# Attention in a four-layer transformer kernel: products and transposes by batch on 64-wide array tiles, projections two pairs ahead

## The diff under test

The second product becomes one product for each batch, whose output goes to that batch's 64 array columns; the transposes are made for each batch on 64 array rows. The projections (and what they need) are made two pairs ahead, the scores one pair ahead. ACT no longer normalises: POOL does it in layers 0 and 2 and VectorE in layer 3. POOL's side sums and key copies stand ahead of the subtractions, and score banks are used in another order.

```diff
-        score_bank = [psS[:, 0, :], psS[:, 1, :], psL[:, :], psQ[:, :]]
+        score_bank = [psQ[:, :], psL[:, :], psS[:, 0, :], psS[:, 1, :]]
 # PE: transposes(i)
-                for half in range(2):
-                    if i:
-                        pe.wait_ge(a_pc, 2 * i - 1 + half)
-                    for j in range(4):
-                        g = 4 * half + j
-                        r = tr(pe, psT[:, half, j * P:(j + 1) * P],
-                               sc[i % 4][:, 2 * g:2 * g + 2, :].rearrange("p h k -> p (h k)"), P)
-                    r.then_inc(a_tr, 1)
+                if i:
+                    pe.wait_ge(a_pc, 2 * i)
+                for j in range(8):
+                    for b in range(2):
+                        q = slice(b * S, (b + 1) * S)
+                        r = nc.tensor.transpose(psT[:, b, j * S:(j + 1) * S],
+                                                sc[i % 4][q, 2 * j:2 * j + 2, :].rearrange("p h k -> p (h k)"), ident[q, q])
+                        if j == 7:
+                            r.then_inc(a_tr, 1)
 # PE: apply_probs(i)
-                    r = mm(o[:, :, 2 * j:2 * j + 2, :], pT[i % 2][:, j, :], vals[i // 2 % 2][:, i % 2, :, 2 * j:2 * j + 2, :],
-                           start=True, stop=True)
+                    hs = slice(2 * j, 2 * j + 2)
+                    for b in range(2):
+                        r = mm(o[b * S:(b + 1) * S, hs, :], pT[i % 2][:, b, j, :], vals[i // 2 % 2][:, i % 2, b, hs, :], start=True, stop=True)
 # PE: attention(a)
-                values(a, 8 * a)
+                values(a, first)
+                scores(first)
+                ln_transposes(first + 1)
+                project(a, first + 1)
                 for c in range(8):
...
-                    scores(cg)
...
                     if c:
                         apply_probs(even)
-                    if c < 7:
-                        ln_transposes(cg + 1)
+                    if c < 6:
+                        ln_transposes(cg + 2)
                     if c:
                         transposes(odd)
+                    if c < 6:
+                        project(a, cg + 2)
                     if c < 7:
-                        project(a, cg + 1)
+                        values(a, cg + 1)
                     if c:
                         if a:
                             cat_transpose(even)
...
                         apply_probs(odd)
                         project_out(a, even)
+                        if a:
+                            cat_transpose(odd)
                     if c < 7:
-                        values(a, cg + 1)
-                    if c and a:
-                        cat_transpose(odd)
-                    transposes(2 * cg)
+                        scores(cg + 1)
...
                     if c:
                         project_out(a, odd)
+                    transposes(2 * cg)
 # ACT: attention(a)
-                    if c < 7:
-                        ln_copy(cg + 1)
+                    if c < 6:
+                        ln_copy(cg + 2)
                     if c:
                         p_copy(odd)
+                    if c < 6:
+                        qk_copy(a, cg + 2)
                     if c < 7:
-                        qk_copy(a, cg + 1)
+                        v_copy(cg + 1)
+                    if c and a:
+                        cat_copy(even)
+                        cat_copy(odd)
...
                     exponent(a, 2 * cg)
-                    if c < 7:
-                        v_copy(cg + 1)
-                    if c and a:
-                        cat_copy(odd)
-                    if c < 6:
-                        normalise_rows(c + 2, cg + 2)
 # POOL: rows_rstd loses its last step (-mean*rstd); normalise_rows is new
+            def normalise_rows(c, cg):
+
+                pool.wait_ge(a_rstd, 2 * cg + 2)
+                pool.wait_ge(a_lnp, cg)
                 for t in range(2):
-                    nc.gpsimd.tensor_scalar(rs[:, t, 2:3], mvA[:, cg % 2, t, 0:1], rs[:, t, 1:2], -1.0, ALU.mult, ALU.mult).then_inc(a_rstd, 1)
+                    last = nc.gpsimd.tensor_scalar(xnA[:, t, :], x[:, c * CH + t * D:c * CH + (t + 1) * D],
+                                                   mvA[:, cg % 2, t, 0:1], rsA[:, cg % 2, t, 1:2], ALU.subtract, ALU.mult)
+                last.then_inc(a_xn, 1)
 # POOL: attention(a)
                     if c < 6:
                         rows_rstd(cg + 2)
-                    subtract(2 * cg)
+                        if a != 2:
+                            normalise_rows(c + 2, cg + 2)
                     if c < 7:
                         if a == 2:
                             side_sum(2 * c + 2)
                         else:
                             key_heads(cg + 1)
-                        if a != 1:
-                            add_bias(c + 1, a)
-                    subtract(2 * cg + 1)
+                    if a != 1:
+                        add_bias(c, a)
+                    subtract(2 * cg)
                     if c < 7 and a == 2:
                         side_sum(2 * c + 3)
+                    subtract(2 * cg + 1)
 # DVE: concat is one operation in layers 2 and 3; attention(a)
-                    if c < 6:
-                        wait_x(c + 2)
-                        a_stats(c + 2, cg + 2)
                     evacuate(a, cg)
+                    if c < 6 and a == 2:
+                        normalise_rows(c + 2, cg + 2)
                     if c:
                         concat(a, even)
                     maximum(2 * cg)
                     maximum(2 * cg + 1)
                     if c:
                         concat(a, odd)
+                    if c < 5:
+                        wait_x(c + 3)
+                        a_stats(c + 3, cg + 3)
+                    if c:
                         residual(a, even)
                         residual(a, odd)
```

More of the change, by code:

```diff
@@ L145, in bass_transformer @@
         mvA = sb("mvA", [P, 2, 2, 2])
-        rsA = sb("rsA", [P, 2, 2, 3])
+        rsA = sb("rsA", [P, 2, 2, 2])
         qT = [sb(f"qT{n}", [P, CH]) for n in range(2)]
@@ L159, in bass_transformer @@
         mx = [sb(f"mx{n}", [P, H]) for n in range(4)]
-        pT = [sb(f"pT{n}", [P, 8, P]) for n in range(2)]
+        pT = [sb(f"pT{n}", [P, 2, 8, S]) for n in range(2)]
         rsum = sb("rsum", [P, 2, H])
@@ L456, in v_product @@
             return psS[r * S:(r + 1) * S, 0, :].rearrange("p (c h d) -> p c h d", c=4, h=H)[:, :, r:H:2, :]
-        score_bank = [psS[:, 0, :], psS[:, 1, :], psL[:, :], psQ[:, :]]
+        score_bank = [psQ[:, :], psL[:, :], psS[:, 0, :], psS[:, 1, :]]
         tail_bank = [psO, psC]
-        OUT = slice(2 * H * 9, 2 * H * 9 + P)
+        OUT = slice(H * 9, H * 9 + P)
         def v_sums(i):
-            return tail_bank[i % 2][:, 0:2 * H * 9].rearrange("p (b h e) -> p b h e", b=2, h=H)
+            return tail_bank[i % 2][:, 0:H * 9].rearrange("p (h e) -> p h e", h=H)
         def staggered(nb, step):
@@ L661, in ln_transposes @@
                 if cg % 8:
-                    pe.wait_ge(a_ev, 4 * (cg - 1) + 3)
+                    pe.wait_ge(a_ev, 4 * max(cg - 2, cg // 8 * 8) + 2)
                 for t in range(2):
@@ L671, in project @@
                 if cg % 8:
-                    pe.wait_ge(a_ev, 4 * (cg - 1) + 4)
+                    pe.wait_ge(a_q, cg)
+                    pe.wait_ge(a_ev, 4 * max(cg - 2, cg // 8 * 8) + 1)
                 mm(psQ[:, 0:CH], w[:, 0, :], lnA[:, :], start=True, stop=True)
@@ L679, in values @@
                 if cg % 8:
-                    pe.wait_ge(a_ev, 4 * (cg - 1) + 1)
+                    pe.wait_ge(a_ev, 4 * (cg - 1) + 3)
                 for n in range(4):
@@ L689, in scores @@
                 n = cg % 2
-                pe.wait_ge(a_km, cg + 1)
+                if cg < 16:
+                    pe.wait_ge(a_km, cg + 1)
                 pe.wait_ge(a_v, cg + 1)
+                pe.wait_ge(a_q, cg + 1 if cg % 8 in (0, 7) else cg + 2)
                 if cg % 8:
@@ L742, in attention @@
             def attention(a):
+                first = 8 * a
                 if a == 0:
@@ L747, in attention @@
                     project(0, 0)
-                values(a, 8 * a)
+                values(a, first)
+                scores(first)
+                ln_transposes(first + 1)
+                project(a, first + 1)
                 for c in range(8):
-                    cg = 8 * a + c
+                    cg = first + c
                     even, odd = 2 * cg - 2, 2 * cg - 1
-                    scores(cg)
[L753 to L757, removed]
                     if c:
                         apply_probs(even)
-                    if c < 7:
-                        ln_transposes(cg + 1)
+                    if c < 6:
+                        ln_transposes(cg + 2)
                     if c:
                         transposes(odd)
+                    if c < 6:
+                        project(a, cg + 2)
```

(99 more changed lines are left out.)

## What the kernel has to compute

```python
x = x + _L0_xattn_ref(_layernorm(x), ctx, ctx, mask, ...)           # masked softmax attention
x = x + _L0_ffn_ref(_layernorm(x), ...)                             # 8 experts, top 1
x = x + _L1_xattn_ref(_layernorm(x), ctx, W, b); x = x + _L1_ffn_ref(_layernorm(x), ...)
x = x + _L2_xattn_ref(_layernorm(x), ctx, Wq, Wkv, Wo, rel_bias)    # scores + relative bias
x = x + _L2_ffn_ref(_layernorm(x), ...)
x = x + _L3_xattn_ref(_layernorm(x), ctx, ctx, side, side, ...)     # scores*scale + attn_mask + 2 side
x = x + _L3_ffn_ref(_layernorm(x), ...)                             # 8 experts, top 2, and shared
# each attention:
scores = einsum('bhqd,bhkd->bhqk', q, k)          # scaled, biased or masked by layer
attn = softmax(scores, axis=-1)
out = einsum('bhqk,bhkd->bhqd', attn, v)          # heads joined, then @ Wo (+ bo)
```

## Baseline

| What | Before |
| --- | --- |
| median of 3 runs | 713.27 us (711.8 to 714.46) |
| profiled execution, its own time | 712.68 us |
| profiled execution, span | 710.9 us |
| PE busy | 584.7 us (82%) |
| PE weight loads busy | 456.3 us (64%) |
| DVE busy | 372.0 us (52%) |
| ACT busy | 315.2 us (44%) |
| POOL busy | 354.5 us (50%) |
| granted clock of PE, mean | 0.832 |
| share of the ending chain | PE 42%, POOL 19%, issue 13%, DVE 11% |

### Profiler output for the unedited kernel

The page is one execution under the profiler, slowest core; times in us unless marked ns, Lnnn a source line. Parts: engine busy times, 40 slices in busy tenths (PEclk is TensorE's granted clock), DMA queues, the critical chain, the costliest instruction groups (busy, mean ns, idle before and its releaser), DMA issues.

```text
span 710.9 us, 13366 instructions
## 1 busy us (share of the span) xinstructions
PE 584.7 (82%) x4273; PEld 456.3 (64%) x4273; DVE 372.0 (52%) x1130; ACT 315.2 (44%) x669; POOL 354.5 (50%) x409
## 2 busy tenths in 40 slices
PE   3899998676999288889997897888787859999990
PEld 2678878543777156568886665667677748866560
DVE  2658767860444467467765244356545673334343
ACT  2266663122333023367663344666663225455550
POOL 0476663471344333366762227786874157436551
PEclk9599997555999669989996698798996559999995
DMA  7480000058121690000000002644700022213226
GB/s 181 89 234 2 2 2 4 1 103 136 37 60 27 177 153 1 2 1 1 2 1 1 0 1 36 84 60 70 102 11 0 16 64 89 62 46 79 72 60 177
DMA packets 86376, 39.97 MB, mean 56 GB/s; under 512 B 48560, under 2 KB 82543, under 8 KB 86310
## 3 DMA queue, kind: packets, MB, share of 16 engines
q1 hardware_dynamic: 77478, 30.66, 21.2%
q0 software_dynamic: 3584, 6.36, 3.0%
q10 hardware_dynamic: 5248, 2.11, 2.0%
HBM read 28.99 MB, written 10.11 MB: 55 GB/s over the span
## 4 chain that ended last, share of the span: by engine, by line
PE 42%; POOL 19%; issue 13%; DVE 11%; DMA 6%; ACT 6%; SPq 2%; POOLq 0%; DVEq 0%; ACTq 0%
POOL work L1305 7%; PE psC L923 6%; PE psS L900 5%; PE psS L814 3%; PE psT L830 3%; PE psT L356 3%; PE psL L356 3%; PE psO L722 3%; PE psC L722 3%; POOL pay L1322 3%; PE psO L356 2%; POOL k_heads L1315 2%; DMA work<-dispatched 2%; DVE work L1541 2%; DMA results<-work 2%
## 5 line engine op out<-in xcount | busy, mean ns | idle before, releaser
L1305 POOL TENSOR_TENSOR work<-work,mx 128x1024 f32<-128x1024 f32 x48 | 91.3, 1904 | 80.5 <-DVE mx L1549 80.5
L1397 POOL DMA_INDIRECT results<-work x64 | 62.1, 971 | 91.7 <-DVE work L1828 73.7
L923 PE MATMUL psC<-expert_w,hT 128*128 (+2 forms) x480 | 70.9, 284 | 2.2 <-DVE work L1828 1.7
L1072 ACT ACTIVATE work<-work 128x1024 f32<-128x1024 f32 x48 | 50.9, 1060 | 33.9 <-POOL work L1305 33.9
L356 PE MATMUL psT<-first_tab,work 128*128 128x128 f32 x384 | 57.8, 300 | 9.7 <-ACT work L1072 9.5
L923 PEld LDWEIGHTS psC<-expert_w,hT 88*128 88x128 f32 (+1 forms) x480 | 59.7, 191 | 7.6 <-issue 4.0
L1397 POOL DMA_INDIRECT dispatched<-pay,slot x48 | 47.9, 998 | 30.2 <-DVE slot L1774 16.5
L1079 ACT ACTIVATE pT<-psT 128x512 f32<-128x512 f32 x96 | 52.9, 594 | 15.3 <-PE psT L356 13.2
L722 PEld LDWEIGHTS psO<-vals,pT 128*128 128x128 f32 x384 | 49.6, 209 | 13.5 <-ACT pT L1079 12.3
L900 PE MATMUL psS<-expert_w,xnF 128*128 x128 | 58.1, 537 | 0.1
L356 PEld LDWEIGHTS psT<-first_tab,work 128*128 128x128 f32 x384 | 48.1, 154 | 14.5 <-ACT work L1072 14.5
(11 more groups left out here) (302 smaller groups left out, 1260.9 us busy)
## 6 DMA issues: line engine op xcount, KB each, us to landing
pay<-in_fside_Bx16xSxS SPq DMA_DIRECT2D x32, 256.0 KB, 6.0
work<-dispatched SPq DMA_DIRECT2D x64, 65.0 KB, 1.9
pay<-results SPq DMA_DIRECT2D x12, 256.0 KB, 4.5
expert_w<-in_L_ffn_W SPq DMA_DIRECT2D x1, 2048.0 KB, 8.7
expert_w<-in_L_ffn_W SPq DMA_DIRECT2D x8, 256.0 KB, 6.7
dispatched<-pad_row SPq DMA_DIRECT2D x17, 65.0 KB, 2.2
tok_in<-batch_scratch ACTq DMA_DIRECT2D x2, 512.0 KB, 8.7
results<-work POOLq DMA_INDIRECT x64, 2.3
```

The costliest lines, as they stand in the source:

```text
L923: r = mm(psC[:, 0:D], hbT[q % 2][0:kk, f * P:(f + 1) * P], w, start=(f == 0), stop=(f == chunks - 1))
L1072: act(sc[i % 4], sc[i % 4], ACT.Exp, scale=2.0 if a == 2 else 1.0).then_inc(a_exp, 1)
L1305: nc.gpsimd.tensor_tensor(sc[m], sc[m], mx[m][:, :].unsqueeze(2).broadcast_to([P, H, S]), ALU.subtract).then_inc(a_sub, 1)
L1397: nc.gpsimd.indirect_dma_start(dst, bass.IndirectOffsetOnAxis(ap=places, axis=0), src, None, bounds_check=limit, oob_is_err=False).then_in ...
```

## Expected

The third attention was taken as bound by a POOL and VectorE ring, the first two by PE. 713.3 us less 20 (third) and 3 (first two) gave 690 us, range 676 to 705.

## Measured

Run time went up by 3.1%.

The changed kernel takes 733.9 us (median of 4 runs, 730.69 to 738.61) against 712.53 us (median of 4 runs) for the kernel before: ratio 1.031, 95% interval 1.027 to 1.036. It is slower by 21 us, where 690 us was forecast. Each ratio further down is to the kernel before as it was run beside that experiment (medians 710.1 to 714.4 us); medians are over all runs of a kernel, while ratios leave out one slow run each of two experiments (715.5 and 716.4 us).

A forecast was written before the change was run, and what follows sets the result against it.

The forecast's parts named there:

- Forecast for the first two attentions: First and second attention: PE binds, only cheaper PE work helps; saving, ended idle time and new bubble leave 3 us over sixteen periods.
- the new wait for both copies: First two attentions: even transposes stand right before the product needing them, so both copies, 1.09 us, are exposed every period.
- Forecast for the product by batch: Second product: 32 passes of 64 weight columns replace 16 of 128; 1.96 us falls by 0.3 us each.
- The half-height transposes: Transposes on PE: 16 of 64 rows instead of 8 should stay near 1 us if row tiles overlap.
- the strongest way to a slower kernel: Half-height transposes do not overlap, cost 1 us more each, 48 in all; time about 718 us; chance of slower 0.09.
- Forecast for the third attention: Third attention: period falls from 13.79 us to 11, giving back 2.8 us in each of seven periods, about 20 us.
- the ring of subtractions, side sums, evacuation and maximum: Third attention: this chain of POOL and VectorE sets the 13.79 us period; moving the side sums ahead shortens it.
- the normalisation only as work that ACT loses: Attention loops: ACT loses the normalisation, but ACT does not bind; no size given.
- A subtraction, a side sum and 5 us on VectorE: Third attention: evacuation waits for one subtract and one side sum (1.9 + 2.3 us), then 5 us on VectorE, about 9.5 us.
- the 0.6 us in which PE idled in each period: First two attentions: 0.6 us of PE idling, set with the 0.6 us saving against the bubble of exposed copies.

## Looking back

### Why the prediction was wrong

The main cause: the new order makes PE wait twice in each period of the second and third attention, 1.2 us for the copies of the probabilities and 1.3 us for the copy of the transposed heads, and after these waits TensorE's granted clock falls from 1.00 to 0.50 (2.4 to 1.2 GHz). The second attention's mean clock went from 0.98 to 0.74 and its usual period from 10.3 to 13.8 us. Seven periods, of which the first and the last were shorter, took 92.0 us for 73.2: 18.8 us, nearly the whole loss of 21 us. The third attention, whose mean clock went from 0.85 to 0.71, won nothing where 20 us had been forecast. These two make up nearly all of the 44 us between the forecast, 690 us, and the measured 733.9. The cause is shown by adding work: with eight unused 128x128 products a period put into these two waits, and nothing else altered, the kernel took 707.9 us for 733.9, and the period was 10.7 us once the clock held.

- Forecast for the first two attentions: cheaper PE work, less idle time and the new wait for both copies nearly cancel, 3 us won over sixteen periods. This step failed. It priced a wait at its own length, as if PE's speed were given. With it, and with a second one that was not foreseen, much of the work behind ran at half speed: the second attention lost 18.8 us. (The first won 2.2.) That the wait would be there was right, and its length nearly (1.09 us of copies forecast, 1.23 us idle).
- The second wait, before the output projection, was not seen. On ACT, the copy of the even tile's transposed heads had stood before the copy of the values; the change puts it behind, and the values' copy waits for the odd product to free its buffer. Moving that one copy back ahead gave 707.8 us, a ratio to the kernel before of 0.994 (0.990 to 0.998).
- Forecast for the product by batch: 0.3 us less for each of two a period. The direction was right and the size too small: 1.11 us for 1.96, so 0.85 us each. The half-height transposes were to stay near 1 us; they took 0.71 us for 1.04 at full clock. What the forecast held to be the strongest way to a slower kernel, transposes that do not overlap, did not come about. The Trainium skill ("TensorEngine Tiling (Array Packing)", Key Properties) says that tiles of the array load weights and multiply independently; 16 half-height transposes in less time than 8 full ones agree with it.
- These forms alone, on the old order, took 695.95 us, a ratio of 0.981 (0.975 to 0.986). The new order alone, with the old forms, took 775.7 us, 1.093 (1.086 to 1.100). Together they gave 1.031: the cheap forms bought back part of what the order cost.
- Forecast for the third attention: the ring of subtractions, side sums, evacuation and maximum opens, 13.8 us a period become 11, 20 us won. The ring did open: POOL's share of the ending chain of the whole kernel fell from 19% to 5%. But PE at a mean clock of 0.71 took its place, and the seven periods took 98.3 us for 97.8. With the heads' copy moved ahead and the other wait filled with unused products, they took 85.5 us, so 12 us were there, not 20: the period stopped at 12.2 us. There PE waits 1.3 us a period for VectorE's normalisation. The forecast counted the normalisation only as work that ACT loses; that VectorE gains it, behind the evacuation, was put at nothing. Most of these operations take 0.35 us and the longest 2.4 us, and why is open, as is how much of the missing 8 us they hold.
- A gain is not out of reach: that same kernel, with unused products on PE, took 698.4 us, ratio 0.977 (0.972 to 0.983). But the new forms on the old order gave as much, so that the new order, even with its clock mended, has not been shown to win anything over them. An order meant to close both waits without added work kept one of them (1.5 us, behind an exponent), at 727.5 us; what a clean one would give stays open.
- Some of the forecast's figures do not follow from its terms, though none decides the outcome. Half-height transposes that do not overlap were priced at 48 us and the time then at about 718, where 48 on top of 690 are 738. A subtraction, a side sum and 5 us on VectorE (1.9, 2.3 and 5 us) were added up to 9.5 us and are 9.2. And the 0.6 us in which PE idled in each period is that of the first attention (2.4 us in 43.1); in the second PE idled 0.8 us in 40, 0.2 a period, so less was there to win.

### What to carry to other kernels

Before an order is changed on TensorE where it binds at full clock, look for each new place where it waits, and price it twice: at its own length, and with the work after it at half speed. The second price was due here for waits of 1.2 to 1.5 us in each period, and not for those of up to 0.8 us that the old order with the new forms had. Follow the in-order queue of every helper engine too: a copy that is put behind another one inherits all that the other waits for. When the granted clock of a stretch falls with a change, a few unused products in the idle places tell cheaply whether the clock is the cause or the symptom.

### What the runs showed of the hardware

- Waits of 1.2 and 1.3 us in a period in which PE is otherwise busy were enough to halve the clock for about half of the time. One such wait of 1.2 us in each period gave both: three periods of about 10 us at 1.00, then two of 12.7 and 12.9 us with a fallen clock, in one run of one loop. Three shorter waits a period (0.8, 0.3 and 0.2 us, old order with new forms) left it at 1.00 from 320 to 360 us.
- The busy share of a stretch did not tell the two apart: with the old order and the new forms PE was busy 57.9 of 69.2 us (84%) in the second attention, at a mean clock of 0.97; with the heads' copy moved, 67.3 of 78.9 us (85%) at 0.78. A slow clock itself makes PE busy for longer, so such a share is no measure of the work.
- Eight full-height fp32 transposes of 128x128 took 1.04 us and sixteen half-height ones of the same data 0.71 us, at full clock; sixteen passes of the second product on 128 weight columns took 1.96 us and thirty-two on 64 took 1.11 us.
- The clock also makes equal code unequal: the first attention, the same in three kernels (the changed one, and two that differ from it in the later attentions only: the heads' copy moved, and products added in both waits), took 77.8, 82.6 and 86.7 us for seven periods at mean clocks of 0.88, 0.82 and 0.77. A single profile of such a stretch is a sample.
